# Two sets of tiles transposed by the DMA engines, SBUF to SBUF, in an attention and 4-bit feed-forward layer

### What does this kernel compute?

```python
qkv = jnp.einsum('bsh,oh->bso', x, w_qkv) + b_qkv
q, k, v = jnp.split(qkv, 3, axis=-1)
probs = softmax(jnp.einsum('bqh,bkh->bqk', q, k) / sqrt(H))
out = jnp.einsum('bsh,oh->bso', jnp.einsum('bqk,bkh->bqh', probs, v), w_out) + b_out
x = layernorm(x + out)                              # x1
w_up = ((w_up_q - 7.5) * repeat(w_up_scale, 64, axis=1)).T
x2 = relu(x @ w_up + b_up + x @ w_up_lora_a @ w_up_lora_b)
w_down = ((w_down_q - 7.5) * repeat(w_down_scale, 64, axis=1)).T
x = layernorm(x + x2 @ w_down + b_down + x2 @ w_down_lora_a @ w_down_lora_b)
```

### What does the change do?

The sync engine's queue issues eight transposing DMAs from the softmax strips `s_p` to `pT`, and eight from the strips `s_x1b` to `x1T`. The transposing matmuls, the identity matrix, the PSUM views for them and the ScalarE copies are gone. Whoever waited for a transpose or its copy now waits for the DMA's semaphore: the projections, `t1`, and the writers of `s_p` and `s_x1b`, which have two buffers as before. The loads of the residual stay behind the transposes of P on this queue, the first loads of the down weights behind those of x1.

```diff
             e.dma_start(s_bu[:, :], bu[:, :]).then_inc(d_cst, 16)
+            for n in range(NS):
+                e.wait_ge(v_nrm, n + 1)
+                e.dma_start_transpose(pT[:, :, n * 128:(n + 1) * 128], s_p[n % 2][:, :]).then_inc(d_tp[n % 2], 16)
             e.wait_ge(p_s, 32)
...
+            for s in range(NS):
+                e.wait_ge(v_x1, s + 1)
+                e.dma_start_transpose(x1T[:, :, s * 128:(s + 1) * 128], s_x1b[s % 2][:, :]).then_inc(d_tx[s % 2], 16)
             e.wait_ge(p_o, 32)
             load_dn(0)
...
                     mm.then_inc(p_s, 1)
-                    if k == 2 and n > 0:
-                        transposes(n - 1)
...
-                    e.wait_ge(a_tp, 8)
                     for b in range(2):
-                        if b == 1:
-                            transposes(NS - 1)
-                            e.wait_ge(a_tp, 16)
+                        for t in d_tp:
+                            e.wait_ge(t, 32 * (b + 1))
...
                     mm.then_inc(p_o, 1)
-                    if n == NP - 1 and s >= 2:
-                        x1_transposes(s - 2)
...
                 e.wait_ge(v_o, 27 + b)
-                e.wait_ge(a_xt, 8 + 8 * b)
+                for t in d_tx:
+                    e.wait_ge(t, 32 * (b + 1))
...
             up(0, 0)
-            x1_transposes(6)
             up(1, 0)
-            x1_transposes(7)
...
                 e.wait_ge(v_sm, 5 * n + 3)
                 if n >= 2:
-                    e.wait_ge(p_tp, 2 * n - 2)
+                    e.wait_ge(d_tp[n % 2], 16 * (n // 2))
...
             if s >= 2:
-                e.wait_ge(p_tx, 2 * s - 2)
+                e.wait_ge(d_tx[s % 2], 16 * (s // 2))
```

More of the change, by code:

```diff
@@ L74, in build_program @@
     bdnl = dram("bdnl", [128, D], F32, kind="ExternalInput")
-    ident = dram("ident", [128, 128], F32, kind="ExternalInput")
     y = dram("y", [TO, D], F32, kind="ExternalOutput")
@@ L120, in build_program @@
     s_bu = sb("s_bu", NU, F32, CO + 192)
-    s_id = sb("s_id", 128, BF16, CO + 448)
     s_adn = sb("s_adn", NU * R, BF16, CO + 704)
@@ L147, in build_program @@
         pb = [en(nc.psum_tensor(f"pb{i}", [128, 512], F32)) for i in range(8)]
-        tb = [pb[6][:, :].bitcast(BF16), pb[7][:, :].bitcast(BF16)]
-        tb3 = [t.rearrange("p (c n) -> p c n", n=128) for t in tb]
         def S(name):
             return en(nc.semaphore(name))
-        d_cst, d_idn, d_adn, d_xh, d_res, d_bob = (S(n) for n in (
-            "d_cst", "d_idn", "d_adn", "d_xh", "d_res", "d_bob"))
+        d_cst, d_adn, d_xh, d_res, d_bob = (S(n) for n in (
+            "d_cst", "d_adn", "d_xh", "d_res", "d_bob"))
         d_fst = [S(f"d_fst{c}") for c in range(DC)]
@@ L163, in build_program @@
         d_dq = [S(f"d_dq{i}") for i in range(2)]
+        d_tp = [S(f"d_tp{i}") for i in range(2)]
+        d_tx = [S(f"d_tx{i}") for i in range(2)]
         d_y = S("d_y")
         p_q, p_g, p_s, p_x, p_c, p_o = (S(n) for n in ("p_q", "p_g", "p_s", "p_x", "p_c", "p_o"))
[L167 to L171, removed]
+        p_cq, p_t1, p_up, p_ad, p_dn = (S(n) for n in (
+            "p_cq", "p_t1", "p_up", "p_ad", "p_dn"))
+        a_ev, a_sd, a_t1, a_up, a_x1, a_n2 = (S(n) for n in (
+            "a_ev", "a_sd", "a_t1", "a_up", "a_x1", "a_n2"))
         v_cst, v_cacc, v_cq, v_mx, v_sm, v_nrm, v_bo = (S(n) for n in (
@@ L191, in gpsimd_prog @@
                 panel(wq, n, n)
-            e.dma_start(s_id[:, :], ident[:, :]).then_inc(d_idn, 16)
             e.dma_start(s_adn[:, :], adn[:, :]).then_inc(d_adn, 16)
@@ L235, in sync_prog @@
                 e.dma_start(acc[:, s, :], xr[s * 128:(s + 1) * 128, :]).then_inc(d_res, 16)
-            e.wait_ge(p_tp, 16)
+            for t in d_tp:
+                e.wait_ge(t, 8 * NS)
             e.dma_start(s_bob[:, :], bo[0:1, :].to_broadcast([128, D])).then_inc(d_bob, 16)
@@ L246, in sync_prog @@
             load_dn(1)
-            e.wait_ge(p_tx, 16)
+            for t in d_tx:
+                e.wait_ge(t, 8 * NS)
             e.dma_start(s_bdnb[:, :], bdn[0:1, :].to_broadcast([128, D])).then_inc(d_bdnb, 16)
@@ L319, in tensor_prog @@
             mm.then_inc(p_cq, 1)
[L321 to L334, removed]
             e.wait_ge(d_xh, 64)
@@ L373, in tensor_prog @@
                                 (lambda c, b=b: px_group(c, b)) if first else None)
[L375 to L384, removed]
             for n in range(NP):
@@ L510, in scalar_prog @@
                                  AF.Copy).then_inc(a_ev, 1)
[L512 to L516, removed]
             for n in range(NS):
-                if n > 0:
-                    p_evict(n - 1)
                 e.wait_ge(v_sm, 5 * n + 3)
                 if n >= 2:
-                    e.wait_ge(p_tp, 2 * n - 2)
+                    e.wait_ge(d_tp[n % 2], 16 * (n // 2))
                 for k in range(4):
@@ L537, in scalar_prog @@
                 px_evict(c, 0)
-            p_evict(NS - 1)
             for c in range(4):
@@ L549, in scalar_prog @@
                                  bias=s_bqkv[:, 2 * DC + c:2 * DC + c + 1]).then_inc(a_ev, 1)
[L551 to L555, removed]
             for s in range(NS):
@@ L560, in scalar_prog @@
                              bias=s_eps[:, 0:1]).then_inc(a_sd, 1)
-                if s >= 2:
-                    x1_evict(s - 2)
             def t1_evict(b):
@@ L585, in scalar_prog @@
             up_evict(0, 0)
-            x1_evict(6)
             up_evict(1, 0)
-            x1_evict(7)
             up_evict(2, 0)
@@ L852 @@
         "bdnl": b_dn,
-        "ident": np.eye(128, dtype=np.float32),
     }
```

### What does the profiler show before the change?

The page is one execution under the profiler, slowest core; times in us unless marked ns, Lnnn a source line. Parts: engine busy times, 40 slices in busy tenths (PEclk is TensorE's granted clock), DMA queues, the critical chain, the costliest instruction groups (busy, mean ns, idle before and its releaser), DMA issues.

```text
span 1682.8 us, 19297 instructions; the slowest of 8 cores (1680.3 to 1682.8 us)
## 1 busy us (share of the span) xinstructions
PE 1640.7 (97%) x7760; PEld 746.3 (44%) x7760; DVE 643.5 (38%) x667; ACT 259.4 (15%) x394; POOL 68.2 (4%) x130
## 2 busy tenths in 40 slices
PE   6699999999999999999999999999999999999997
PEld 2244444444444444544444444444444444444443
DVE  0111002232100025754486454445544544544557
ACT  0211112322111100235010010010010110100112
POOL 6010100000000000000000000000000000000000
PEclk9899999999999999999999999999999999999999
DMA  9997453009363642142021030020020110210114
GB/s 146 168 169 126 69 81 51 1 7 259 60 97 54 100 64 38 32 107 63 13 63 32 13 82 25 19 70 19 26 70 13 48 47 13 57 32 13 32 51 150
DMA packets 37622, 108.56 MB, mean 65 GB/s; under 512 B 4384, under 2 KB 6432, under 8 KB 36256
## 3 DMA queue, kind: packets, MB, share of 16 engines
q0 software_dynamic: 19680, 54.83, 21.7%
q1 hardware_dynamic: 17856, 52.49, 10.3%
HBM read 153.74 MB, written 8.39 MB: 96 GB/s over the span
## 4 chain that ended last, share of the span: by engine, by line
PE 95%; DMA 2%; POOL 1%; issue 0%; DVE 0%; ACT 0%; DVEq 0%; ACTq 0%; POOLq 0%
PE pb L421 26%; PE pb L445 26%; PE pb L285 25%; PE pb L345 7%; PE pb L397 7%; DMA s_ring<-wq 2%; PE pb L432 2%; PE pb L426 2%; POOL s_xT L188 1%; POOL s_ring L189 1%; PE pb L382 0%; PE pb L408 0%; PE pb L449 0%; PE pb L330 0%; DVE s_acc L755 0%
## 5 line engine op out<-in xcount | busy, mean ns | idle before, releaser
L421 PE MATMUL pb<-s_x1T,s_uw 128*128 128x512 bf16 x2048 | 462.9, 379 | 0.0
L445 PE MATMUL pb<-s_dw,s_x 128*128 128x512 bf16 x2048 | 449.6, 379 | 0.0
L445 PEld LDWEIGHTS pb<-s_dw,s_x 128*128 128x128 bf16 x2048 | 199.8, 98 | 243.2 <-issue 3.5
L421 PEld LDWEIGHTS pb<-s_x1T,s_uw 128*128 128x128 bf16 x2048 | 200.3, 98 | 241.2
L737 DVE TENSOR_TENSOR s_acc<-pb,s_acc 128x512 f32<-128x512 f32 x224 | 154.1, 691 | 215.7 <-PE pb L445 215.2
L664 DVE SCALAR_TENSOR_TENSOR s_uw<-s_uq,s_su 128x2048 bf16<-128x2048 int8 x64 | 146.6, 2291 | 197.2 <-PE pb L426 197.2
L575 ACT ACTIVATE s_x<-pb,s_bu 128x512 bf16<-128x512 f32 x128 | 87.9, 687 | 772.9 <-PE pb L426 772.9
L681 DVE SCALAR_TENSOR_TENSOR s_dw<-s_dq,s_sd 128x2048 bf16<-128x2048 int8 x64 | 145.9, 2283 | 5.6 <-DMA s_sd<-sd 5.6
L285 PE MATMUL pb<-s_pT,s_ring 128*128 128x512 bf16 x512 | 110.8, 379 | 1.9 <-ACT s_pT L515 1.9
L345 PE MATMUL pb<-s_xT,s_gT 128*128 128x512 bf16 x512 | 111.8, 379 | 0.0
L397 PE MATMUL pb<-s_ring,s_ctx 128*128 128x512 bf16 x512 | 111.5, 379 | 0.0
(11 more groups left out here) (78 smaller groups left out, 615.2 us busy)
## 6 DMA issues: line engine op xcount, KB each, us to landing
s_uq<-wu SPq DMA_DIRECT2D x64, 256.0 KB, 2.6
s_dq<-wd SPq DMA_DIRECT2D x32, 512.0 KB, 4.0
s_ring<-wk POOLq DMA_DIRECT2D x16, 512.0 KB, 30.2
s_ring<-xn POOLq DMA_DIRECT2D x16, 512.0 KB, 11.9
s_acc<-xr SPq DMA_DIRECT2D x8, 1024.0 KB, 17.2
s_ring<-wv POOLq DMA_DIRECT2D x16, 512.0 KB, 11.9
s_ring<-wo POOLq DMA_DIRECT2D x16, 512.0 KB, 11.5
y<-s_acc SPq DMA_DIRECT2D x16, 512.0 KB, 3.6
```

Source lines behind the costliest of these rows:

```text
L421: e.matmul(pb[bank][:, :], uw[u % 4][:, c, :], x1T[:, c, b * 512:b * 512 + 512], start=(c == 0), stop=False)
L445: mm = e.matmul(pb[2 + k % 4][:, :], x2[:, i, s * 128:(s + 1) * 128], dt[:, i, :], start=(i == 0), stop=(i == GS - 1 and g < NG - 1))
```

### How long did it take before?

| | before |
|---|---|
| time, median | 1684.27 us |
| profiled execution: its own time, its span | 1684.37 us, 1682.8 us |
| granted TensorE clock over the span | 0.994 |
| busy: TensorE, weight loads, VectorE, ScalarE | 1640.7, 746.3, 643.5, 259.4 us |
| TensorE on the chain of waits that ended last | 95% |
| stretch of the scores (265 to 376 us): TensorE busy, share of DMA time | 111.0 of 111.0 us, 0.08 |
| stretch of the output projection (602 to 716 us): the same | 113.86 of 114.0 us, 0.28 |

### What was predicted before the run?

The prediction took TensorE to bound the kernel: 1684.3 - 18.8 us of removed work gives 1665.5 us if nothing waits. A transfer price between 4.0 and 5 us made it 1668 us, range 1664 to 1740.

### What happened to the run time?

The edit saved 0.98% of the run time.

The changed kernel takes 1668.14 us (median) where the kernel before takes 1684.28: the ratio is 0.9902, with a 95% interval of 0.988 to 0.9925. In one execution of each kernel one die ran at a lower clock and the time was over 120 us longer (1807.75 and 1925.77 us): the medians include it, the ratio does not.

What follows compares the result with a forecast made beforehand.

Steps and rivals of the forecast that it cites:

- TensorE bounds the kernel, so what leaves its queue comes off the end: Whole kernel: TensorE is busy for 97% of the span, so time off its queue shortens the run unless new waits appear.
- 18.8 us are removed at most: TensorE's queue: transposes of P (8.5 us) and x1 (8.4 us) go, plus a 1.9 us wait for a PSUM copy.
- One P transfer has 7.5 us: Second half of P projection: last P tile normalised at 381.8 us, needed at 389.3, leaving 7.5 us for one transfer.
- 16.2 us hold four x1 transfers, 34.3 us hold eight; the price is between 4 and 5 us each: Low-rank products: the first needs four x1 transfers within 16.2 us, the second eight within 34.3; at 4.0 us nothing waits.
- The wait feared for the first low-rank product: First low-rank product, needing four x1 tiles: at 5 us per transfer it would wait 3.8 us.
- The prediction charged 2.5 us: Allowance for waits on x1 transfers, priced between 4.0 and 5 us each: forecast 1668 us instead of 1665.5.
- A transposing transfer takes five plain ones, about 1840 us: Slow case: 20 us per transfer, x1 126 us late and P 50 us late; slower by over 2% had chance 0.32.

### Why was the prediction right?

**The main cause.** The gain is TensorE time. Moving both transposes to the DMA engines took 256 transposing matmuls and a wait of 1.9 us for a copy off the engine that is busy for 97% of the span, and the kernel went from 1684.28 to 1668.14 us (0.9902). On one core's stages the scores lost 6.3 us, the P product 2.9, the output projection 5.7 and the first up products 0.7. The two halves were also moved alone: P alone gave a ratio of 0.994, and x1 alone 0.995 once two loads that collide with its transfers were held back.

**"TensorE bounds the kernel, so what leaves its queue comes off the end."** Right: stages without transposes take exactly their 512 matmuls, 110.5 us, and what follows is shifted as a whole (the last stretch is 898.7 us before and 898.8 after).

**"18.8 us are removed at most."** The busy rows of the transposes, 8.5 and 8.4 us, were taken at face value, 1.06 us for a block of sixteen. The stages give 6.3 / 7 = 0.90 us for a block in the scores and 5.7 / 6 = 0.95 in the output projection: the end of a block overlaps what follows. In the kernel before, the product at 715.62 us starts 0.89 us after a block whose busy time is 1.06 us:

```profile
714.73 1.06 PE L382 MATMUL pb<-s_id,s_x1b 128*128 128x128 bf16 x16
```

With the first up products at 65.6 us when nothing waits (with the two loads held; 1.8 less than before), the removed work is 6.3 + 2.9 + 5.7 + 1.8 = 16.7 us, the 1.9 us copy wait in it. This term was 2.1 us too large.

**"One P transfer has 7.5 us."** Right: each lands in 4.3 to 4.6 us, the last one too, though the residual's loads are issued behind it on the same queue, and the second half of the P product starts without a gap.

**"16.2 us hold four x1 transfers, 34.3 us hold eight; the price is between 4 and 5 us each."** Only the number was met, by the median landing (4.6 us); the step is wrong. The prediction set the x1 transfers one behind another at one price, and it is not one price. Back to back a transfer takes 2.5 us (204 to 211 GB/s when every x1 strip was transposed twice); alone it lands after 4.3 us; and beside the two loads of the down scales and the low-rank down weights it took up to 13.6 us, and up to 20.0 with x1 alone. The wait feared for the first low-rank product didn't come: the fourth strip's transfer was issued at 693.6 us and landed 4.3 us later, 2.3 us before that product. A wait came for the second product instead, 0.9 us on the slowest core, 1.1 us of stage time (66.7 against 65.6), by a path that the prediction put at nothing: the two loads slowed the transfers of strips 5 and 6, the last strip could be written only when strip 5's buffer was free (VectorE waited 7.7 us), and its transfer could be issued only at 713.4 us, when the issue of strip 6 had held the queue for 9.3 us. The prediction charged 2.5 us. So the 1668 us rest on two terms that were too large by 2.1 and 1.4 us and partly cancel, and the outcome on a start 1.1 us shorter, which the prediction didn't count and which scatters by more than that. That the forecast came within 0.2 us of the measured 1668.14 is luck.

**"A transposing transfer takes five plain ones, about 1840 us."** Not borne out as a price of the transfer. But a single transfer can take that long: with x1 alone by DMA, the transfer of strip 5 did take 20 us beside the two loads, held the buffer that strip 7 needed, and left TensorE idle for 3.0 to 8.1 us; its granted clock then stood at 0.50 (the 1.2 GHz level) on the slowest core, and the whole gain was gone (ratio 1.001). Holding the two loads until the strips are transposed brought it back (0.995, longest transfer 8.3 us, no wait).

**What stays open.** Why the same two loads lengthen the same transfers to 9.6 to 13.6 us in the changed kernel and to 14.8 to 20.0 us when P stays on TensorE. In a repeat, executions of the changed kernel took 1667.3 to 1675.0 us; that a longer collision on one core makes this difference is likely (with x1 alone and the loads held, four executions took 1677.1 to 1677.8 us) but wasn't traced. How much of the gain the missing identity load makes, some 0.7 us by the time of the first score in eight traces, wasn't tested alone either.

### What carries over to other kernels?

Where TensorE is the bound, count a block of small matmuls by how much longer its stage is than the stage without it, not by its busy row, which here was 1.06 us against 0.90 to 0.95. Moving work to the DMA engines is priced by what else they carry at that moment: list the loads that start within the window, and hold those that have time (the low-rank down weights aren't needed until the last group) behind the transfers that a product waits for. A double buffer that is freed by such a transfer passes its delay on two strips later (VectorE's 7.7 us here), so look at the slowest transfer, 13.6 us, rather than at the median of 4.6.

### What did the runs show of the hardware that was not expected?

The transposing transfers are made of small packets: packets under 512 B rose from 4384 to 37520, 33136 for sixteen strips or about 2071 for each 512 KB, which is some 256 B a packet; GpSimd's queue (q0) moves 54.80 MB in 19536 packets, 2.8 KB each. After:

```profile
DMA packets 70754, 116.86 MB, mean 70 GB/s; under 512 B 37520, under 2 KB 39568, under 8 KB 69392
...
q0 software_dynamic: 19536, 54.80, 21.9%
```

Beside the two loads the core's total rate fell to 58 GB/s in one stretch of 4 us with the engines counted as full (x1 alone by DMA), where transfers alone reached 204 to 211. The trace's packet records show who loses: on core 3 of the changed kernel the transfers moved 1559 packets of 256 B between 702 and 704 us, and 42 and 18 in the two stretches of 2 us from 706 to 710, in each of which 73 packets of 4 KB of the two loads were moved. Why the small packets lose isn't shown.

The Trainium skill's Advanced Engine Details and Errata (X-Bar Transpose) expects 350 to 400 GB/s of transposing transfers, as fast as plain ones. The landing of one alone comes near that (4.3 us against a median of 3.3 to 4.0 for plain loads of 512 KB); the sustained rate here is 204 to 211 GB/s, so the measurement decides. The Trainium skill's VectorE: DVE Perf Modes (The three transpose paths) has 1309 ns by the DMA for a 128x128 block; here a transfer of sixteen blocks landed in 4.3 us, and took 2.5 us when transfers followed one another, so the blocks of one transfer do not go in turn at that price.

TensorE's idle stretch of 8.1 us, with x1 alone by DMA, had a second price: its granted clock stood at 0.50 when it resumed, and sixteen matmuls took 6.05 us in place of 3.45. The stage was 76.3 us against 65.6 without the collision, 10.7 us, of which the idle time is 8.1.
